# A decoder layer on one core: batch 0 stacked on TensorE, normalising and splitting moved off VectorE

### Which function is being tuned?

```python
x = LN(x + (LN((x+pe) + attn(x+pe)) * gamma + beta))         # self-attention, softmax over 512 keys
x = LN(x + xattn(x, ctx))    # 77 context rows; softmax over the top 32 scores of each head
probs = softmax(x @ wg); top 2 of 8 experts, weights renormalised
y = sum_e comb[:, e] * ((silu(x @ w1[e]) * (x @ w3[e])) @ w2[e])
out = LN(x + y)              # LN: (x - mean) / sqrt(var + 1e-5)
```

### Which lines change?

For batch 0 the stacked rows of KS and QS are made on PE, by multiplying the parts with 0/1 selection matrices of 32 columns, three blocks of 32 output rows beside one another in a bank: 3 matmuls of 512 columns for a head's keys, 9 for its queries. ACT copies the keys' bank into KS and DVE the queries' bank into QS. The first four heads are stacked before the first maximum, the others among the maxima. The context's work and the loads of the experts' weights move to place 26 of unit 0's list. Batches 1 to 3 are still stacked by DMA. In every unit the normalising goes from DVE to ACT (scale 1/std, bias -mean/std), adding epsilon and forming the bias to POOL, and the splitting of the maxima to POOL.

```diff
+def stack_steps(g):
+
+    return [(name, at(0), 4 * g + j) for j in range(4) for name in ("stack_keys", "stack_queries")]
+
+
 def schedule_self(par, x=None, tail=None, first=None, select=None, join=None, ffn=None, lag=LAG,
-                  start=False):
+                  start=False, stacked=False):
 
     before = 1 - par
     beside = merge(
+        *([spread(stack_steps(g), [8 * g - 8 + n for n in range(8)]) for g in range(1, G)] if stacked else []),
+        spread([("context", x, 0)] if stacked else [], (26,)),
...
+            + stack_steps(0)
+            + schedule_self(0, at(0), lag=SHORT_LAG, stacked=True)
...
+    "stack_keys": (1, "keys_set", lambda x, i, n: i + 1),
+    "stack_queries": (1, "queries_set", lambda x, i, n: i + 1),
...
+        select_mem = Sc[:, 1, 0:15, :].rearrange("p a b -> p (a b)").bitcast(BF16)
+        thrice = select_mem[:, 0:H * BLOCK].rearrange("p (h r) -> p h r", h=H)
+        moved = select_mem[:, H * BLOCK:H * BLOCK + H * 48].rearrange("p (h r) -> p h r", h=H)
...
@@ SyncE @@
-                        if x.is_unit(0):
-                            sp.wait_ge(s["zeros_ok"], 1)
-                        for part, ready in enumerate(("kq_hi", "kq_mid", "kq_low")):
-                            sp.wait_ge(s[ready], x.batch(2, 1))
-                            stack(KS, kq_p[:, 0], part, True, "kq_moved")
-                        if x.is_unit(0):
-
-                            sp.wait_ge(s["zeros_ok"], 2)
-                            for part, ready in enumerate(("kc_hi", "kc_mid", "kc_low")):
-                                sp.wait_ge(s[ready], 1)
-                                stack(KcS, kc_p, part, True, "kc_moved")
+                        if not x.is_unit(0):
+                            for part, ready in enumerate(("kq_hi", "kq_mid", "kq_low")):
+                                sp.wait_ge(s[ready], x.batch(2, 1))
+                                stack_keys(part)
+                    elif name == "context":
+                        sp.wait_ge(s["zeros_ok"], 2)
+                        for part, ready in enumerate(("kc_hi", "kc_mid", "kc_low")):
+                            sp.wait_ge(s[ready], 1)
+                            stack(KcS, kc_p, part, True, "kc_moved")
...
@@ TensorE @@
-                            context()
-                            misc_last = "context"
+                    elif name == "context":
+                        context()
+                    elif name == "stack_keys":
+                        h = head(i // 4, i % 4)
+                        if i == 0:
+                            te.wait_ge(s["sel_set"], 1)
+                            te.wait_ge(s["kq_hi"], 1)
+                            te.wait_ge(s["kq_mid"], 1)
+                            te.wait_ge(s["kq_low"], 1)
+                        dst = bank_in_turn(place, name, x, i)
+                        for part in range(PARTS):
+                            r = part * BLOCK
+                            last = mm(dst[r:r + BLOCK, :], thrice[:, h, :], kq_p[:, 0, part, :], start=True, stop=True)
+                        last.then_inc(s["keys_up"], 1)
+                    elif name == "stack_queries":
+                        h = head(i // 4, i % 4)
+                        if i == 0:
+                            te.wait_ge(s["kq_hi"], 2)
+                            te.wait_ge(s["kq_mid"], 2)
+                            te.wait_ge(s["kq_low"], 2)
+                        dst = bank_in_turn(place, name, x, i)
+                        for part in range(PARTS):
+                            c = 16 - part * HD
+                            for other in range(PARTS):
+                                r = other * BLOCK
+                                last = mm(dst[r:r + BLOCK, :], moved[:, h, c:c + BLOCK], kq_p[:, 1, part, :],
+                                          start=part == 0, stop=part == PARTS - 1)
+                        last.then_inc(s["queries_up"], 1)
                     elif name == "max":
                         g, j, t = i // 8, i % 8 // 2, i % 2
-                        if i == 0:
-                            te.wait_ge(s["kq_moved"], x.batch(2 * NST * 16, 2 * NST * 16))
+                        if x.is_unit(0):
+                            if i % 8 == 0:
+                                te.wait_ge(s["keys_set"], 4 * g + 4)
+                                te.wait_ge(s["queries_set"], 4 * g + 4)
+                        elif i == 0:
+                            ge(te, "kq_moved", x.batch(2 * NST * 16))
+                        if x.is_unit(0) and i == 0:
+                            te.wait_ge(s["zeros_ok"], 1)
...
@@ ScalarE @@
-                    r = (other * PARTS + part) * HD
+                    r = other * BLOCK + part * HD
...
+            def normalise(dst, ready, finished, x):
+                act.wait_ge(s[ready], x.nth())
+                for t in range(T):
+                    last = copy(dst[:, t, :], hres[:, t, :], scale=rstd[:, t:t + 1], bias=shift[:, t:t + 1])
+                last.then_inc(s[finished], 1)
...
+                    elif name == "context":
+                        context()
+                        load_experts()
+                    elif name == "stack_keys":
+                        act.wait_ge(s["keys_up"], i + 1)
+                        copy(KS[0:KR, head(i // 4, i % 4), :], ring[place % RING][0:KR, :]).then_inc(s["keys_set"], 1)
...
+                    elif name == "tail_norm":
+                        normalise(hn, "rstd1_done", "norm1_done", x)
+                    elif name == "tail_norm2":
+                        ge(act, "jresid_done", x.unit(1, -1))
+                        normalise(x1[:, x.par], "rstd2_done", "x1_done", x)
+                    elif name == "join_norm":
+                        ge(act, "yresid_done", x.unit(1, -1))
+                        normalise(x2[:, x.par], "rstd3_done", "x2_done", x)
+                    elif name == "ffn_norm":
+                        normalise(yo, "rstd4_done", "out_done", x)
...
@@ GpSimd @@
-            nc.gpsimd.memset(QS[64:P, :, :].bitcast(U32), 0).then_inc(s["queries_clear"], 1)
-            pool.wait_ge(s["queries_clear"], 1)
-            link(nc.gpsimd.memset(neg_half[:, :], -0.5))
-
-            def context():
+            nc.gpsimd.memset(select_mem[:, :].bitcast(U32), 0).then_inc(s["sel_clear"], 1)
+            link(nc.gpsimd.memset(neg_half, -0.5))
+            link(nc.gpsimd.memset(epsilon, EPS))
+            link(nc.gpsimd.memset(zero, 0.0))
...
-                tt(rstd[:, :], veps[:, :], neg_half[:, :], ALU.pow).then_inc(s[result], 1)
+                link(tt(veps[:, :], mv[:, :, 1], epsilon, ALU.add))
+                link(tt(rstd[:, :], veps[:, :], neg_half, ALU.pow))
+                link(tt(shift, shift, rstd[:, :], ALU.mult))
+                tt(shift, zero, shift, ALU.subtract).then_inc(s[result], 1)
...
+                    elif name == "split_max":
+                        pool.wait_ge(s["maxed"], x.nth(HT * i + HT - 1, MT))
+
+                        ge(pool, "max_turned", x.nth(i - 2, 2))
+
+                        whole = nmax[:, 2 * i:2 * i + 2, :, :].rearrange("p s j t -> p t j s")
+                        part = nparts[:, i].rearrange("p t a (j s) -> p t a j s", s=2)
+                        rest = nrest[:, :, :].rearrange("p t (j s) -> p t j s", s=2)
+                        none = zero.unsqueeze(2).unsqueeze(3).to_broadcast([P, T, H // 4, 2])
+                        link(tt(part[:, :, 0], whole, none, ALU.subtract))
+                        link(tt(rest, whole, part[:, :, 0], ALU.subtract))
+                        link(tt(part[:, :, 1], rest, none, ALU.subtract))
+                        tt(part[:, :, 2], rest, part[:, :, 1], ALU.subtract).then_inc(s["max_split"], 1)
...
@@ VectorE @@
-            link(v.memset(KS[64:P, :, :].bitcast(U32), 0))
+            dve.wait_ge(s["const_in"], 16)
+            dve.wait_ge(s["sel_clear"], 1)
+            by_head = ident[:, :].rearrange("p (d h) -> p h d", h=H)
+            v.tensor_copy(moved[:, :, 16:24], by_head)
+            for n in range(PARTS):
+                last = v.tensor_copy(thrice[:, :, n * HD:(n + 1) * HD], by_head)
+            last.then_inc(s["sel_set"], 1)
...
-                v.tensor_scalar(veps[:, :], mv[:, :, 1], EPS, None, ALU.add).then_inc(s[ready], 1)
-
-            def normalise(dst, ready, finished, x):
-                dve.wait_ge(s[ready], x.nth())
-                for t in range(T):
-                    last = v.tensor_scalar(dst[:, t, :], hres[:, t, :], mv[:, t, 0:1], rstd[:, t:t + 1], ALU.subtract, ALU.mult)
-                last.then_inc(s[finished], 1)
+                last.then_inc(s[ready], 1)
...
+                    if name in ("tail_project", "join_project", "ffn_out") and normed:
+                        dve.wait_ge(s[normed[0]], normed[1].nth())
+                    if name in NORMED:
+                        normed = (NORMED[name], x)
...
```

(98 more changed lines are left out.)

### Where does the old version spend its time?

How to read it: one execution, slowest core, us unless ns; L and a number is a source line. 1 busy time by engine, 2 the same in 40 slices (tenths; PEclk the granted TensorE clock), 3 DMA queues, 4 the chain that set the end, 5 groups by cost and what they waited for, 6 DMA issues and landing times. The chain is left out here.

```text
span 996.5 us, 16350 instructions
## 1 busy us (share of the span) xinstructions
PE 756.4 (76%) x4590; PEld 516.2 (52%) x4590; DVE 687.9 (69%) x3925; ACT 471.0 (47%) x922; POOL 311.6 (31%) x302
## 2 busy tenths in 40 slices
PE   3077494278888887698979877598878788869897
PEld 2013232134566455474757446374666456658686
DVE  4071499668985898279966878378986897797300
ACT  2006163128534763248424744248634864644553
POOL 5000113102332425132432315233332315424443
PEclk8559578558998998798988978798999999979999
DMA  5950102510010005300020004400020001000000
GB/s 101 146 202 8 24 3 45 83 19 8 1 22 4 7 23 74 52 2 13 1 24 2 7 24 56 69 2 12 1 24 2 8 1 25 1 6 1 0 6 6
DMA packets 31523, 27.78 MB, mean 28 GB/s; under 512 B 2195, under 2 KB 30791, under 8 KB 31047
## 3 DMA queue, kind: packets, MB, share of 16 engines
q1 hardware_dynamic: 25815, 15.69, 9.7%
q10 hardware_dynamic: 5616, 11.02, 5.9%
HBM read 10.59 MB, written 1.05 MB: 12 GB/s over the span
## 5 line engine op out<-in xcount | busy, mean ns | idle before, releaser
L1003 POOL TENSOR_TENSOR hh<-xe_mem 128x512 f32<-128x512 f32 x128 | 162.6, 1271 | 341.2 <-ACT xe_mem L757 329.1
L1071 DVE TENSOR_REDUCE nmax<-bank 128x1 f32<-128x512 f32 x256 | 166.2, 685 | 135.2 <-PE bank L612 134.6
L1126 DVE MATCH_REPLACE8 Sc<-top_next,Sc 128x77 f32<-128x77 f32 x768 | 161.0, 224 | 0.0
L612 PE MATMUL bank<-KS,QS 96*128 96x512 bf16 x256 | 114.0, 481 | 59.9 <-DMA QS<-kq_p 53.2
L757 ACT ACTIVATE xe_mem<-bank 128x512 f32<-128x512 f32 x128 | 76.3, 596 | 167.9 <-PE bank L736 158.8
L736 PE MATMUL bank<-x2T,w_sb 128*128 128x256 f32 x512 | 143.5, 405 | 4.2 <-issue 2.8
L742 PE MATMUL bank<-hh,w_sb 128*128 128x256 f32 x512 | 138.5, 394 | 9.6 <-POOL hh L1003 9.6
L736 PE MATMUL bank<-xeT,w_sb 128*128 128x256 f32 x512 | 140.4, 399 | 0.0
L825 ACT ACTIVATE pool_mem<-bank 128x512 f32<-128x512 f32 x192 | 106.4, 634 | 31.8 <-PE bank L628 25.5
L736 PEld LDWEIGHTS bank<-x2T,w_sb 128*128 128x128 f32 x512 | 101.7, 204 | 28.0 <-issue 6.7
L1131 DVE MAX8 top_next<-Sc 128x8 f32<-128x77 f32 x768 | 116.2, 224 | 0.0
(11 more groups left out here) (129 smaller groups left out, 959.2 us busy)
## 6 DMA issues: line engine op xcount, KB each, us to landing
w_sb<-in_w ACTq DMA_DIRECT2D x3, 2048.0 KB, 26.4
KS<-kq_p SPq DMA_DIRECT2D x36, 128.0 KB
QS<-kq_p ACTq DMA_DIRECT2D x36, 128.0 KB
pool_mem<-qc_p SPq DMA_DIRECT2D x72, 64.0 KB
pool_mem<-in_x SPq DMA_DIRECT2D x4, 256.0 KB, 2.8
pool_mem<-in_pe SPq DMA_DIRECT2D x4, 256.0 KB, 3.3
xu<-in_x SPq DMA_DIRECT2D x8, 128.0 KB, 4.4
out<-yT SPq DMA_DIRECT2D x8, 128.0 KB, 1.9
```

Of the source, the lines that this page charges most:

```text
L612: mm(bank_in_turn(place, name, x, i)[:, :], QS[0:KR, head(g, j), q0:q0 + P], KS[0:KR, head(g, j), :], start=True, stop=True).then_inc(s["s ...
L1003: tt(hh[:, i % 2, :], sg[:, i % 2, :], h3s[:, i % 2, :], ALU.mult).then_inc(s["hidden_done"], 1)
L1071: v.tensor_reduce(nmax[:, g, j, t:t + 1], ring[place % RING][:, :], AX.X, ALU.max, negate=True).then_inc(s["maxed"], 1)
L1126: v.match_replace(tile, top, tile, TAKEN).then_inc(s["select_step"], 1)
```

### How fast was the old version?

| what | value |
|---|---|
| time, median of 3 runs | 998.95 us (998.23 to 998.97) |
| the profiled execution: its own time, its span | 998.33 us, 996.5 us |
| PE busy | 756.4 us (76%) |
| DVE busy | 687.9 us (69%) |
| ACT busy | 471.0 us (47%) |
| POOL busy | 311.6 us (31%) |
| granted PE clock, mean | 0.858 |
| experts' weights | 3 loads of 2,048 KB, median 26.4 us from issue to landing |

### Did it help?

The kernel now needs 0.67% more time.

| | before | after |
|---|---|---|
| time, median of 7 runs each | 998.48 us (995.87 to 1000.34) | 1006.32 us (1002.12 to 1009.14) |
| ratio to before | | 1.0067 (95% interval 1.0043 to 1.0091) |
| the profiled execution: its own time, its span | 998.33 us, 996.5 us | 1006.32 us, 1004.5 us |
| PE busy | 756.4 us | 772.0 us |
| DVE busy | 687.9 us | 642.9 us |

The change made the kernel slower, by 0.67%, although DVE is busy 45 us less. Three lists of rows answer to those shown of before.

The account below looks back on a forecast made before the run. The prediction took the start as bound by DMA and the steady part as paced by DVE, though not alone. From 999 us it took 12 (5 start, 7 VectorE's relief), giving 987 us, range 968 to 1,004.

Parts of the forecast that it names:

- the new start: Start, batch 0 stacked by matmuls instead of DMA: a 9 us lead partly given back, 5 us kept.
- the relief of VectorE: Steady part: normalising, epsilon and splits leave VectorE, about 50 us in all, of which 7 us counted as gain.
- About 50 us: Steady part, off VectorE: 64 normalisings (29 us), 32 epsilon additions (7.3 us) and the splits.
- The first maximum: Start: four heads' stacking matmuls cost some 5 to 7 us, so it comes at about 26 us instead of 49.90.
- the transposed scores: Start: twelve heads cost perhaps 8 us, context and weights' issue about 10, so they start near 62 us, before 71.34.
- The blocks of 32 rows: Stacking matmuls on PE: three blocks taken as overlapping, since 16 value matmuls ran in 1.07 us.
- queue behind the context's nine stackings: Start: second half's small DMA issued behind nine stackings (39.52 us to issue before), giving back part of 9 us, keeping 5.
- The named way to end slower: Second half's DMA waits for stacking and weights, some 15 us later; ACT's waits for POOL eat the rest: 1,010 us.

### Why was the prediction wrong?

The forecast was 987 us, a gain of 12: 5 us from the new start and 7 us from the relief of VectorE. Measured were 1006.32 us, a ratio of 1.0067. The new start alone came out at 1.0043, some 4 us slower. The relief of VectorE alone came out at 1.0013 (0.9976 to 1.0050), and beside the new start at 2 us slower; that is the sum of a loss by the normalising and a win by the splits. Both terms of the forecast came out with the wrong sign.

**The main cause is the normalising on ScalarE.** With the normalising and epsilon put back on VectorE and all else as changed, the kernel takes 993.35 us, a ratio of 0.9919 to before; so this part costs 1.5% of the time beside the rest. Added alone to the kernel before, it makes it slower by 0.76% (1007.76 us). The prediction saw that "ACT now does the normalising in its own order" and that POOL's chain gets longer, gave ScalarE's waits no term in the sum, and counted 7 us of gain for VectorE's relief: that is the step that failed.

How it costs is seen best in the last normalising of the experts' output, which comes among the exponentials of another unit. The timeline of ScalarE before, where L825 is the exponential, the first line the copy of the experts' output, and the last the copy of the second half's maxima:

```profile
330.98 0.38 ACT L757 ACTIVATE yT<-bank 128x256 f32<-128x256 f32 x1
332.11 0.60 ACT L825 ACTIVATE pool_mem<-bank 128x512 f32<-128x512 f32 x1 [0.75 <-PE bank L628]
...
336.85 0.36 ACT L757 ACTIVATE mrow<-bank 24x256 bf16<-24x256 bf16 x1
```

And after (L889 is the exponential, L809 the others):

```profile
330.71 0.38 ACT L809 ACTIVATE yT<-bank 128x256 f32<-128x256 f32 x1
335.42 0.88 ACT L809 ACTIVATE yT<-hres,mv,rstd 128x128 f32<-128x128 f32 x2 [4.33 <-POOL mv L1010]
336.21 0.57 ACT L889 ACTIVATE pool_mem<-bank 128x512 f32<-128x512 f32 x1
...
340.93 0.36 ACT L809 ACTIVATE mrow<-bank 24x256 bf16<-24x256 bf16 x1
```

Before, the next exponential came 1.13 us after the copy of yT; after, it came 5.50 us behind it, for ScalarE waits 4.33 us for POOL with the exponentials behind it in its queue. POOL could hardly be sooner; the timeline of VectorE and GpSimd after, in the same stretch:

```profile
333.55 0.25 DVE L1134 BATCH_NORM_AGGREGATE mv<-stats 128x2 f32<-128x6 f32 x2
333.63 0.21 POOL L1063 TENSOR_TENSOR nparts<-nrest,nparts 128x16 bf16<-128x16 f32 x1
...
333.88 0.19 POOL L1007 TENSOR_TENSOR veps<-mv,constants 128x2 f32<-128x2 f32 x1
...
335.19 0.19 POOL L1010 TENSOR_TENSOR mv<-constants,mv 128x2 f32<-128x2 f32 x1
```

VectorE has the mean and variance at 333.80, the last split ahead in POOL's own list ends at 333.84, POOL takes up the chain at 333.88, and the bias is ready at 335.4. (With the splits left on VectorE the same wait of ScalarE was 5.17 us, so the split on POOL is not what makes it.) TensorE waits for ScalarE's exponentials to free its banks, as its timeline after shows:

```profile
336.92 0.27 PE L670 MATMUL bank<-ident_b,nparts 128*24 128x128 bf16 x2 [2.26 <-ACT pool_mem L889]
...
340.13 1.09 PE L680 MATMUL bank<-QS,KS 99*128 99x256 bf16 x4 [2.42 <-ACT W_mem L889]
```

It idles 2.26 and 2.42 us, and the second half's maxima are copied at 340.93 instead of 336.85. The Trainium skill's page "TensorE: Matmul & The Clock Gate", section "Architectural detail: the array is 16× 32×32, not 1× 128×128", says of ScalarE's and VectorE's queues that they are strictly first in, first out; the trace agrees with its 4.33 us.

This happens in each of five units, with a wait of 4.33 to 4.38 us in three and 1.33 us in two. Between sending the two halves of the maxima the kernel before takes 96.0 us in five units together, the changed one 108.3, and with the normalising back on VectorE 92.9. The 12.3 us are more than the whole loss of 8 us, and part of them is won back: with normalising, epsilon and splits moved but batch 0 stacked by DMA, the stretches take 108.3 us too and the kernel only 0.1% more than before. The first half's maxima are sent, before and after, at

```profile
319.04 0.76 SPq L527 DMA_DIRECT2D QS<-mrow  x1
...
767.15 0.76 SPq L527 DMA_DIRECT2D QS<-mrow  x1
```

```profile
318.77 0.76 SPq L550 DMA_DIRECT2D QS<-mrow  x1
...
769.73 0.77 SPq L550 DMA_DIRECT2D QS<-mrow  x1
```

These four units take 451.0 us instead of 448.1, 2.9 more, although their four stretches are 9.6 longer. From the last of these sends to the end of the span it is 234.8 us instead of 229.4: 5.4 of the 8 us that the two profiles lie apart fall behind 767 us. Of these, 2.7 are once more the stretch between the last unit's two halves, and 1.3 come after the last copy of yT, where only the last normalising and the store of its result are left (7.3 us to the end instead of 6.0). In one profile each, this end takes 234.1 to 234.9 us in the four kernels with the normalising on ScalarE, and 226.5 to 230.5 in the four others.

The other, smaller part of the cost is latency. The timeline before, from the mean and variance to the first reader, at the first normalising:

```profile
97.07 0.25 DVE L1035 BATCH_NORM_AGGREGATE mv<-stats 128x2 f32<-128x6 f32 x2
97.35 0.17 DVE L1037 TENSOR_SCALAR veps<-mv 128x2 f32<-128x2 f32 x1
97.67 0.71 POOL L929 TENSOR_TENSOR rstd<-veps,neg_half 128x2 f32<-128x2 f32 x1 [70.56 <-DVE veps L1037]
98.41 0.60 DVE L1042 TENSOR_SCALAR hn<-hres,mv,rstd 128x128 f32<-128x128 f32 x2 [0.89 <-POOL rstd L929]
...
99.09 0.72 POOL L959 TENSOR_TENSOR hn<-hn,brow 128x256 f32<-128x256 f32 x1 [0.72 <-DVE hn L1042]
```

And after:

```profile
95.72 0.25 DVE L1134 BATCH_NORM_AGGREGATE mv<-stats 128x2 f32<-128x6 f32 x2
...
96.05 0.19 POOL L1007 TENSOR_TENSOR veps<-mv,constants 128x2 f32<-128x2 f32 x1 [36.60 <-DVE mv L1134]
96.33 0.71 POOL L1008 TENSOR_TENSOR rstd<-veps,constants 128x2 f32<-128x2 f32 x1
97.12 0.20 POOL L1009 TENSOR_TENSOR mv<-mv,rstd 128x2 f32<-128x2 f32 x1
97.39 0.19 POOL L1010 TENSOR_TENSOR mv<-constants,mv 128x2 f32<-128x2 f32 x1
97.62 0.88 ACT L809 ACTIVATE hn<-hres,mv,rstd 128x128 f32<-128x128 f32 x2 [3.74 <-POOL mv L1010]
98.57 0.72 POOL L1042 TENSOR_TENSOR hn<-hn,brow 128x256 f32<-128x256 f32 x1 [0.99 <-ACT hn L809]
```

2.02 us have become 2.85 (97.07 to 99.09; 95.72 to 98.57): two more operations on POOL, and 0.88 us for the pair of normalisings on ScalarE where VectorE took 0.60. The Trainium skill's page "ScalarE: Activation LUTs", section "What ACT_TABLE_LOAD costs", gives 186 ns and 0.833 ns for each element, and 93 ns more for each per-partition operand; an estimate by that page for one of 128 elements with two such operands is 479 ns, and the trace has 485. With the normalising on VectorE but POOL's chain kept at four operations the distance was 2.57 us and the ratio 0.9966. So the chain is worth about 0.5%, not clear of the noise, and ScalarE's part about 1.0%, clear of it. The operation itself did not get longer in the whole: all 64 normalisings kept ScalarE busy for 28.0 us (14.0, 7.0 and 7.0 for x, yT and hn), VectorE for 31.6. That ScalarE's part is its waiting, and not the 28 us of work put on it, is read from the stretch above (4.33 us of waiting, 0.88 of work); no run tried the normalising at another place of ScalarE's list.

**The relief of VectorE was real, but not where it was counted.** About 50 us were forecast to leave VectorE; with the three moves alone, batch 0 still stacked by DMA, 53 did (634.5 us busy instead of 687.9), in the whole change 45, for the new start puts some 8 on it. The step that took 7 us of that as gain did not ask of each of the three moved pieces what would have to wait behind it in its new place. The splits are four small operations behind the last maximum, on an engine that has idle time there, and on POOL they win 0.6% to 1.2% (two pairs of kernels that differ only in them: 1.0076 against 1.0013, with intervals that just touch, and 1.0043 against 0.9919). Before, the page has 135.2 us in which VectorE waits for score matmuls. The Trainium skill's page "Perfetto Trace Analysis", section "Optimizing Scalar/DVE Operations", says that moving work to ScalarE may pay where VectorE is saturated; here it was busy 69% of the span, and the runs show that the normalising's move did not pay.

**The start was even better than foreseen, up to its last step.** The first maximum was put at about 26 us and came at 24.32; the transposed scores were put near 62 and came at 51.62, for from the first maximum to them it took 5.9 us more than before where some 15 had been counted. The blocks of 32 rows do overlap: nine matmuls of 512 columns took 0.82 us, where a single one takes 0.38. That the second half's maxima would queue behind the context's nine stackings was foreseen too, with 5 us kept. It took everything, and this is the second step that failed: 5 us of gain were counted, and some 4 of loss were measured. These maxima were sent at 67.43 us and landed at 77.9, after PE had idled 13.12 us, and the first tail was no earlier than before (108.14 against 107.76). With the new start alone the kernel took 1003.10 us, a ratio of 1.0043. With the context's stackings sent behind those maxima in the whole change, the ratio was 1.0023 (0.9997 to 1.0050) instead of 1.0067, and the wait was still 8.75 us, beside the weights' loads, which the new order had moved into the same stretch, and beside the stackings sent right behind. Which of the two holds it was not tried.

What stays open is why the start costs 0.4% and does not merely break even. The profile with the start alone is 2.2 us behind before at the first tail and 6.7 us behind at 224 us, and no run isolates that stretch. With the splits on POOL as well (993.35 us) that lag is gone: the profile of that kernel is at 224.44 us where before is at 224.51.

**The named way to end slower** was this queue, with the maxima 15 us later than before, and ScalarE's waits for POOL, at 1,010 us. Both mechanisms were there; but the maxima came 3.4 us earlier than before and not 15 later, and the larger part of the damage is ScalarE's. The time of 1006.32 us lay outside the range of 968 to 1,004. Slower had been given a chance of 0.25.

### What carries over to other kernels?

An operation that waits for a short chain across engines should stand on an engine that has nothing urgent behind it: an engine that takes its list in order pays the wait with everything behind it (here 4.33 us ahead of the exponentials). Before moving work off a busy engine, ask of each piece what will wait for it; here the splits' move won 0.6% to 1.2% and the normalising's lost 0.8% to 1.5%. A stretch that becomes longer is not yet a loss: here 12.3 us more in five stretches stood beside 8 us in the whole, and in another kernel beside about 1. And work that is moved away from an idle stretch (here loads and stackings) takes its transfers along, to a place where others wait for the queue.

### What did the hardware show beyond what was expected?

A wait can be paid for again after it ends. The windows of after, around its 13 us wait (window, length; busy time and instructions of PE, weight loads, DVE, ACT and POOL; granted clock, DMA share, GB/s):

```profile
66.00:77.80 11.80, 0.00 (x0) 0.00 (x0) 0.00 (x0) 0.19 (x1) 0.00 (x0) 0.62 0.71 243
77.80:82.00 4.20, 4.12 (x26) 1.76 (x26) 0.00 (x0) 1.19 (x3) 0.00 (x0) 0.50 0.03 6
```

And of before at the same work:

```profile
76.00:82.00 6.00, 5.32 (x64) 2.72 (x65) 0.44 (x3) 5.77 (x12) 0.00 (x0) 1.00 0.10 27
```

After 11.8 us without a matmul the granted clock is 0.50 of full speed, the lower level of 1.2 GHz, and the sixteen value matmuls take 1.94 us; before, with 1.00 granted, the same sixteen took 1.07.

In one kernel the time goes with the mean granted clock: with the normalising back on VectorE it ran 984.35 us at 0.887 and 998.24 us at 0.870. The kernel before does not show it so: 997.88 us at 0.848 and 999.92 us at 0.862. And a transfer of 12 KB, issued ahead of the nine stackings but beside 6 MB of loads, took some 10 us to land (61.20 to 71.5 us); in a quiet stretch of the kernel before, the same transfer took some 2 us (79.05 to 81.3 us).
